# Another split of the first loads over two queues, parameters loaded last, and five operations for the Strassen sums

**Trace summary.** One profiled execution on the slowest core, in us unless ns is written; L12 is line 12 of the kernel. 1 busy time (PEld: TensorE's weight loads), 2 busy tenths in 40 slices (PEclk: granted clock), 3 DMA queues, 4 the chain that ended last, 5 costly groups with the idle time before them and its releaser, 6 DMA issues.

```text
span 116.0 us, 1355 instructions
## 1 busy us (share of the span) xinstructions
PE 111.0 (96%) x531; PEld 91.1 (79%) x531; DVE 103.2 (89%) x115; ACT 63.1 (54%) x61; POOL 0.2 (0%) x4
## 2 busy tenths in 40 slices
PE   7999999997999999999999999999999998999981
PEld 7888888885888888888888888888888876888850
DVE  0567896899999999999999999999999999999742
ACT  4459871699912998069609931990490697200000
POOL 0000000000000000000000000000000000000000
PEclk9999999999999999999999999999999999999999
DMA  3999999999779694895948567583920000000000
GB/s 61 419 392 417 418 354 431 427 424 434 335 229 420 261 328 147 339 427 184 388 98 357 169 282 215 245 286 166 339 113 0 0 0 0 0 0 6 0 0 1
DMA packets 4198, 26.44 MB, mean 228 GB/s; under 512 B 732, under 2 KB 992, under 8 KB 2144
## 3 DMA queue, kind: packets, MB, share of 16 engines
q1 hardware_dynamic: 4048, 26.22, 58.9%
q10 hardware_dynamic: 144, 0.13, 0.3%
HBM read 26.35 MB, written 0.00 MB: 227 GB/s over the span
## 4 chain that ended last, share of the span: by engine, by line
DVE 56%; PE 14%; DMA 14%; issue 12%; ACT 1%; SPq 1%; DVEq 0%
DVE lo L239 22%; DMA raw<-features 14%; DVE lo L302 10%; PE x_acc L351 9%; DVE sums L284 7%; DVE lo L305 5%; DVE sums L293 4%; DVE sums L289 4%; DVE sums L281 2%; PE q L390 2%; DVE sums L287 1%; PE x_acc L390 1%; PE q L460 1%; ACT hi L200 1%; SPq L172 1%
## 5 line engine op out<-in xcount | busy, mean ns | idle before, releaser
L239 DVE TENSOR_TENSOR lo<-raw,hi 128x2560 fp32r<-128x2560 f32 (+6 forms) x37 | 53.1, 1468 | 2.5 <-ACT hi L200 2.2
L200 ACT ACTIVATE hi<-raw 128x1280 fp32r<-128x1280 f32 (+5 forms) x45 | 44.8, 1054 | 7.8 <-DMA raw<-features 7.8
L351 PE MATMUL x_acc<-lo,hi 128*128 128x512 f32 x104 | 33.3, 389 | 0.0
L351 PE MATMUL x_acc<-hi 128*128 128x512 f32 (+1 forms) x106 | 30.4, 388 | 0.1
L351 PE MATMUL x_acc<-hi,lo 128*128 128x512 f32 x104 | 30.1, 389 | 0.0
L229 ACT ACTIVATE hi<-sums 128x1536 fp32r<-128x1536 f32 x7 | 10.4, 1492 | 26.5 <-DVE sums L291 26.5
L351 PEld LDWEIGHTS x_acc<-hi 128*128 128x128 f32 x106 | 19.9, 190 | 4.4 <-DVE hi L243 0.4
L351 PEld LDWEIGHTS x_acc<-lo,hi 128*128 128x128 f32 x104 | 19.5, 188 | 4.1
L351 PEld LDWEIGHTS x_acc<-hi,lo 128*128 128x128 f32 x104 | 19.4, 188 | 4.0
L302 DVE TENSOR_TENSOR lo<-sums,hi 128x1536 fp32r<-128x1536 f32 x7 | 12.3, 1750 | 0.0
L390 PE MATMUL q<-hi 128*128 128x512 f32 x28 | 8.8, 395 | 1.3 <-DVE lo L305 1.3
(11 more groups left out here) (34 smaller groups left out, 51.9 us busy)
## 6 DMA issues: line engine op xcount, KB each, us to landing
raw<-features SPq DMA_DIRECT2D x16, 1280.0 KB, 5.6
raw<-features SPq DMA_DIRECT2D x7, 640.0 KB, 8.6
raw<-features SPq DMA_DIRECT2D x2, 256.0 KB, 3.5
par<-params SPq DMA_DIRECT2D x1, 131.0 KB, 11.8
raw<-features ACTq DMA_DIRECT2D x1, 128.0 KB, 3.6
h_bias<-bias_rows SPq DMA_DIRECT2D x2, 0.5 KB
y_bias<-bias_rows SPq DMA_DIRECT2D x1, 0.0 KB
out<-y SPq DMA_DIRECT2D x1, 2.0 KB
```

Source lines behind the costliest of these rows:

```text
L200: act.activation(hi[s][:, cols], raw[r][:, cols], ACT.Copy).then_inc(signal, 1)
L239: dve.tensor_tensor(lo[s][:, cols], raw[r][:, cols], hi[s][:, cols].bitcast(F32), ALU.subtract).then_inc(signal, n)
L351: return pe.matmul(x_acc[b][:, cols], w_part[s][:, at(t, slice(half * P, (half + 1) * P))], x_part[s][:, at(t, x_cols)], start=start, stop ...
```

**Starting point.**

| what | value |
|---|---|
| median of 3 runs | 118.4 us |
| the profiled execution's own time | 117.82 us |
| its span | 116.0 us |
| TensorE busy | 111.0 us (96%) in 531 matmuls |
| VectorE busy | 103.2 us (89%) |
| ScalarE busy | 63.1 us (54%) |
| DMA in | 26.35 MB |
| granted TensorE clock | 1.00 in every stretch |
| `lo` of the sums, 1536 columns (L302), mean of 7 | 1750 ns |
| `lo` of the sums, 1024 columns (L305), mean of 7 | 1218 ns |
| loads of one tile (640 KB), median from issue to landing | 8.6 us |
| load of `par` (131 KB), from issue to landing | 11.8 us |

**Task.**

```python
out1 = white_features @ w_in.T + b_in        # (512, 5120) @ (5120, 256)
out2 = black_features @ w_in.T + b_in
x = clip(concatenate([out1, out2], axis=1), 0, 1)
x = clip(x @ w_h1.T + b_h1, 0, 1)            # 512 -> 32
x = clip(x @ w_h2.T + b_h2, 0, 1)            # 32 -> 32
return x @ w_out.T + b_out                   # 32 -> 1
```

**Patch.** The three pieces of tile 0 are all issued by SyncE. Tile 1 is issued by ScalarE, after a one-column activation that brings its table load forward. The loads of the parameters and of the three bias rows are issued after all feature loads. The columns of `sums` are laid out anew, so that two of the six VectorE operations become one; ScalarE makes the high part of the sums in two equal halves instead of 1536 and 1024 columns, and VectorE the low part in one operation of 2560 columns instead of two.

```diff
--- before.py
+++ after.py
@@ -35,10 +35,9 @@
 
 
 A11, A21, B12, B11, A12, A22, B22, B21 = columns(P, P, 512, 512, P, P, 512, 512)
-SC, SA, SB, SD, D1, D3, D2, D4 = columns(P, P, P, P, 512, 512, 512, 512)
+SC, D1, SB, D2, SA, D3, SD, D4 = columns(P, 512, P, 512, P, 512, P, 512)
 
 PLAIN = (A11, slice(B11.start, B21.stop))
-SUMS = (slice(0, D3.stop), slice(D2.start, D4.stop))
 
 
 def build(nc, features, params, bias_rows, out):
@@ -131,6 +130,7 @@
         pair_loaded = [sem(f"pair_loaded{s}") for s in range(RAW_SLOTS)]
         params_loaded = sem("params_loaded")
         biases_loaded = sem("biases_loaded")
+        table_loaded = sem("table_loaded")
         first_hi = sem("first_hi")
         first_w_hi = sem("first_w_hi")
         first_lo = sem("first_lo")
@@ -167,16 +167,11 @@
 
         @block.sync
         def _(sp):
-            for part in (0, 2):
-                cols = FIRST_PARTS[part]
+            for part, cols in enumerate(FIRST_PARTS):
                 sp.dma_start(raw[0][:, cols], pair_dram[0, :, cols]).then_inc(first_loaded[part], 16)
-            for n in range(1, RAW_SLOTS * TC):
+            for n in range(2, RAW_SLOTS * TC):
                 p, t = divmod(n, TC)
                 sp.dma_start(raw[p][:, at(t, ALL)], pair_dram[p, :, at(t, ALL)]).then_inc(tile_loaded[n - 1], 16)
-            sp.dma_start(par[:, :], params).then_inc(params_loaded, 16)
-            sp.dma_start(h1_bias[:, :], bias_rows[0, 0:P].rearrange("(p c) -> p c", c=1)).then_inc(biases_loaded, 16)
-            sp.dma_start(h2_bias[:, :], bias_rows[0, P:2 * P].rearrange("(p c) -> p c", c=1)).then_inc(biases_loaded, 16)
-            sp.dma_start(y_bias[:, :], bias_rows[0, 2 * P:2 * P + quarters].rearrange("(p c) -> p c", c=1)).then_inc(biases_loaded, 16)
 
             for p in range(RAW_SLOTS, pairs):
                 s = p % RAW_SLOTS
@@ -188,13 +183,21 @@
                     sp.wait_ge(plain_lo, 2 * strassen.index(p - RAW_SLOTS) + 2)
                 sp.dma_start(raw[s][:, :], pair_dram[p]).then_inc(pair_loaded[s], 16)
 
+            sp.dma_start(par[:, :], params).then_inc(params_loaded, 16)
+            sp.dma_start(h1_bias[:, :], bias_rows[0, 0:P].rearrange("(p c) -> p c", c=1)).then_inc(biases_loaded, 16)
+            sp.dma_start(h2_bias[:, :], bias_rows[0, P:2 * P].rearrange("(p c) -> p c", c=1)).then_inc(biases_loaded, 16)
+            sp.dma_start(y_bias[:, :], bias_rows[0, 2 * P:2 * P + quarters].rearrange("(p c) -> p c", c=1)).then_inc(biases_loaded, 16)
+
             sp.wait_ge(y_ready, 1)
             sp.dma_start(out_dram, y[:, :]).then_inc(y_stored, 16)
             sp.wait_ge(y_stored, 16)
 
         @block.scalar
         def _(act):
-            act.dma_start(raw[0][:, WHITE_1], pair_dram[0, :, WHITE_1]).then_inc(first_loaded[1], 16)
+
+            act.activation(h2_act[:, 0:1], zeros[:, 0:1], ACT.Copy).then_inc(table_loaded, 1)
+            act.wait_ge(table_loaded, 1)
+            act.dma_start(raw[0][:, at(1, ALL)], pair_dram[0, :, at(1, ALL)]).then_inc(tile_loaded[0], 16)
 
             def high_part(s, r, cols, signal):
                 act.activation(hi[s][:, cols], raw[r][:, cols], ACT.Copy).then_inc(signal, 1)
@@ -222,13 +225,13 @@
                         high_part(part_slots[p][0], r, at(t, ALL), hi_ready)
                 else:
                     plain, summed = part_slots[p]
-                    made = 6 * strassen.index(p)
+                    made = 5 * strassen.index(p)
                     for cols in PLAIN:
                         high_part(plain, r, cols, plain_hi)
+                    act.wait_ge(sums_made, made + 3)
+                    act.activation(hi[summed][:, 0:D2.stop], sums[:, 0:D2.stop], ACT.Copy).then_inc(sums_hi, 1)
                     act.wait_ge(sums_made, made + 5)
-                    act.activation(hi[summed][:, SUMS[0]], sums[:, SUMS[0]], ACT.Copy).then_inc(sums_hi, 1)
-                    act.wait_ge(sums_made, made + 6)
-                    act.activation(hi[summed][:, SUMS[1]], sums[:, SUMS[1]], ACT.Copy).then_inc(sums_hi, 1)
+                    act.activation(hi[summed][:, D2.stop:D4.stop], sums[:, D2.stop:D4.stop], ACT.Copy).then_inc(sums_hi, 1)
 
             act.wait_ge(pairs_used, last_s + 1)
             act.activation(q1_copy, q1[:, :], ACT.Copy).then_inc(q1_copied, 1)
@@ -269,27 +272,24 @@
                 else:
                     plain, summed = part_slots[p]
                     k = strassen.index(p)
-                    made = 6 * k
+                    made = 5 * k
                     x = raw[r]
                     by_tile = x[:, :].rearrange("p (t n) -> p t n", t=TC)
                     apart = B22.start - B11.start
                     b11_b22 = x[:, B11.start:B11.start + 2 * apart].rearrange("p (u v) -> p u v", u=2)[:, :, 0:batch]
                     b12_twice = x[:, B12].rearrange("p (u v) -> p u v", u=1).broadcast_to([P, 2, batch])
                     if k:
-                        dve.wait_ge(sums_lo, 2 * k)
+                        dve.wait_ge(sums_lo, k)
                     dve.wait_ge(pair_loaded[r], loads(p))
-                    dve.tensor_tensor(sums[:, SC.start:SA.stop].rearrange("p (u v) -> p u v", u=2),
-                                      x[:, A11.start:A21.stop].rearrange("p (u v) -> p u v", u=2),
+                    by_half = sums[:, :].rearrange("p (u v) -> p u v", u=2)
+                    dve.tensor_tensor(by_half[:, :, SC], x[:, A11.start:A21.stop].rearrange("p (u v) -> p u v", u=2),
                                       by_tile[:, :, A21], ALU.subtract).then_inc(sums_made, 1)
-                    dve.tensor_tensor(sums[:, D1.start:D3.stop].rearrange("p (u v) -> p u v", u=2), b11_b22,
-                                      b12_twice, ALU.add).then_inc(sums_made, 1)
-                    dve.wait_ge(sums_made, made + 1)
-                    dve.tensor_tensor(sums[:, SB], x[:, A11], sums[:, SA], ALU.subtract).then_inc(sums_made, 1)
+                    dve.tensor_tensor(by_half[:, :, D1], b11_b22, b12_twice, ALU.add).then_inc(sums_made, 1)
                     dve.wait_ge(sums_made, made + 2)
-                    dve.tensor_tensor(sums[:, D2], sums[:, D1], x[:, B22], ALU.add).then_inc(sums_made, 1)
+                    dve.tensor_tensor(sums[:, SB.start:D2.stop], sums[:, SC.start:D1.stop], x[:, A22.start:B22.stop],
+                                      ALU.add).then_inc(sums_made, 1)
                     dve.wait_ge(sums_made, made + 3)
                     dve.tensor_tensor(sums[:, SD], x[:, A12], sums[:, SB], ALU.subtract).then_inc(sums_made, 1)
-                    dve.wait_ge(sums_made, made + 4)
                     dve.tensor_tensor(sums[:, D4], sums[:, D2], x[:, B21], ALU.add).then_inc(sums_made, 1)
 
                     if slots_free_at[p]:
@@ -297,12 +297,9 @@
                     dve.wait_ge(plain_hi, 2 * k + 2)
                     for cols in PLAIN:
                         low_part(plain, r, cols, plain_lo)
-                    dve.wait_ge(sums_made, made + 6)
-                    dve.wait_ge(sums_hi, 2 * k + 1)
-                    dve.tensor_tensor(lo[summed][:, SUMS[0]], sums[:, SUMS[0]], hi[summed][:, SUMS[0]].bitcast(F32),
-                                      ALU.subtract).then_inc(sums_lo, 1)
+                    dve.wait_ge(sums_made, made + 5)
                     dve.wait_ge(sums_hi, 2 * k + 2)
-                    dve.tensor_tensor(lo[summed][:, SUMS[1]], sums[:, SUMS[1]], hi[summed][:, SUMS[1]].bitcast(F32),
+                    dve.tensor_tensor(lo[summed][:, :], sums[:, :], hi[summed][:, :].bitcast(F32),
                                       ALU.subtract).then_inc(sums_lo, 1)
 
 
@@ -400,7 +397,7 @@
                 seven(q1, lo, A11, hi, B11, plain, plain, stop=last)
                 seven(c11, lo, A12, hi, B21, plain, plain)
                 pe.wait_ge(sums_hi, 2 * k + 2)
-                pe.wait_ge(sums_lo, 2 * k + 2)
+                pe.wait_ge(sums_lo, k + 1)
                 for w_part, x_part in ((hi, hi), (hi, lo), (lo, hi)):
                     starts = first and w_part is hi and x_part is hi
                     stops = last and w_part is lo
```

**Estimate beforehand.** The prediction took TensorE (96% busy) and VectorE to bound the kernel closely. From 118.4 us it took 1.6 us of waits and added a 1.1 to 1.7 us stall: 118.0 us, range 117.1 to 118.9.

**After the run.** Change in run time: +2.4%.

The changed kernel took 121.44 us (median of 6 runs) against 118.45 us for the kernel before in the same rounds: ratio 1.0243, 95% interval 1.0199 to 1.0287. It is slower by about 3 us. The ratio and its interval leave out the changed kernel's longest execution, 123.18 us, which counts as slow; the other five took 120.72 to 122.18 us. The profiled execution took 121.07 us with a span of 119.3 us, against 116.0 us.

What follows compares the result with a forecast made beforehand.

Steps and rivals of the forecast that it cites:

- The landing of tile 1: Start of the kernel: tiles 1 and 2 both land near 8.0 to 8.6 us, stalling TensorE 1.1 to 1.7 us.
- The sum: Whole kernel: 118.4 us less 1.6 us of waits plus a 1.1 to 1.7 us stall, about 118.0 us.
- The strongest way to the other side: Start: tile 1, issued last, lands near 9.2 us behind more of the other queue; a 2.3 us stall makes 119.1 us.
- The sums: VectorE's Strassen pairs: one low part of 2560 columns instead of two saves about 0.1 us in each of seven pairs.
- Late parameters: Load of pair 4: without parameter and bias loads ahead, it lands near 19.6 us, not 20.79, which gives 1.1 us.
- waits that would go: TensorE's two waits for VectorE's `lo` sums, at pair 4 and the last Strassen pair: without them about 1.6 us shorter.

**Why the prediction was wrong.**

The forecast was 118.0 us in a range of 117.1 to 118.9, faster more likely than slower. The kernel went from 118.45 to 121.44 us. The main cause is tile 1's load on ScalarE's queue behind the table load: it reaches the 16 DMA engines together with tiles 2 to 7 on SyncE's queue, lands after tile 2, which is needed later, and TensorE stops for it. With this one load moved, tile 0 loaded as before, and the late parameters and five sums in both, the kernel took 121.79 instead of 118.70 us.

- **The landing of tile 1: this step failed, by its size.** The prediction let the DMA engines keep their rate and the two queues share evenly, so that tiles 1 and 2 would both land at 8.0 to 8.6 us and TensorE would stop for 1.1 to 1.7 us. They did land almost together, but at 11.0 and 10.7 us; tile 1 was used at 10.98 us (6.41 before), and TensorE paused for 2.34 us there and 2.12 us before it, 4.5 us together. The sum left two things out. The engines were slower: 248 GB/s from 4 to 7 us, for 398 before. And the split was not even throughout: tile 1 had 0.40 of 0.74 MB up to 7 us and 0.24 of 1.48 MB from 7 to 11 us.
- **What the second queue costs of it.** With tile 1 on SyncE's queue right behind tile 0, at almost the same time of issue (2.12 for 2.25 us) and a rate as low, tile 1 was used at 9.04 us and the kernel took 119.75 us: by these two traces 1.9 us of the delay, and by the medians 1.7 us of the time, belong to the second queue. Sharing is shown: with SyncE holding tile 2 back until tile 1 had landed, tile 1 was there at 7.28 us. A late start is shown as well: in the kernel in which only tile 1 had moved, its load was issued at 2.68 us, moved nothing from 4 to 6 us while tile 2 came in at full rate, then had 0.66 of 1.62 MB until 10 us. By the Trainium skill, DMA: Bandwidth & Descriptors, section Queues, rings and completion order, each DMA engine goes round-robin over the queues that have work for it, a packet at a time. That both queues move bytes in the same stretch agrees with it; no run here shows how much an engine takes from one queue before it turns to the other.
- **The strongest way to the other side pointed the right way, and its 119.1 us was too mild.** It took tile 1 to land near 9.2 us, behind more of the other queue.
- **Tile 0: missed.** No delay was priced for its third piece. It was used at 7.20 us, where before it followed the second piece at once; this made the 2.12 us pause. With all early loads on SyncE's queue it was used at 5.91 us, and the kernel took 119.75 us, 1.05 us above the same kernel with the old loads. With its second piece on ScalarE's queue again it was on time, but tile 1 alone then stopped TensorE for 3.40 us.
- **The clock: missed.** With the new loads of tiles 0 and 1 alone, after a pause of 3.19 us, the granted clock went to 0.50 (1.2 GHz) for over 3 us, and eight matmuls began 0.42 instead of 0.23 us apart. Of the changed kernel's executions those with a mean granted clock of 1.00 took 120.72, 121.07 and 121.2 us, those with 0.98 took 121.69 and 122.18 us: about 0.9 us more. In the one whose trace is read here (121.07 us) the clock stayed at 1.00, so its 3.3 us of longer span hold nothing of this. By the Trainium skill, Advanced Engine Details and Errata, section Clock Domains, the clock of TensorE's array is gated to 1.2 GHz when it is idle. The level agrees with the 0.50 seen here; with the new loads alone it came about 1 us after the matmuls had started again, with only tile 1 moved shortly before they did.
- **The sums: wrong sign.** The prediction saw that each operation now follows the one it needs, and still counted 0.1 us saved in each pair from the single low part. Measured, a pair took 0.11 us longer: 0.18 us more in the sums, because dependent operations don't overlap, and 0.07 us less in the low part. From the load of pair 4 to the last low part of the sums VectorE took 76.27 instead of 75.49 us.
- **Late parameters: the gain was not there, the second step that failed.** The parameters and biases standing between tile 7 and pair 4 were to be worth 1.1 us. They are 0.13 MB, 0.3 us at 412 GB/s. From tile 7 to pair 4 it took 4.31 us before and 3.71 us with the new loads of tiles 0 and 1 alone, parameters early in both; with the parameters late it took 3.08 us (tile 1 issued at 0.74 us), 3.70 us (the old loads) and 4.63 us (the changed kernel). So the gap doesn't follow the parameters. Nor does it follow the time at which pair 4's load is issued: at 13.45 us in the changed kernel, but at 12.80 us where only tile 1 had moved, with a gap of 3.4 us. What sets it stays open; in all of them the engines moved 412 GB/s or more in the gap.
- **The sum.** The prediction took 1.6 us off for waits that would go and put 1.1 to 1.7 us on for the stall. With parameters and sums changed alone nothing was gained: 118.70 us, ratio 1.0018 (0.999 to 1.0046). In the changed kernel 0.85 us of waiting went, and 4.5 us of pauses came, less 0.6 us of an earlier start.

The account closes on VectorE's side: pair 4 is taken up 2.46 us later (23.25 for 20.79), the chain from there is 0.78 us longer, and TensorE, which waits 0.44 us for its end, is 3.24 us late in a span that grew by 3.3 us. It closes on TensorE's side as well: 4.5 us of new pauses, 0.6 us earlier first product (4.08 for 4.69 us), 0.85 us less waiting for the sums (0.44 for 1.29 us), about 3.0 us. Both engines were near the limit before, and both are now.

What stays open is why the DMA engines moved only 290 to 297 GB/s from 3 to 10 us when the second queue was empty in the first 2 us (the changed kernel, the one with the new loads alone, and the one with tile 1 on SyncE), and 403 to 410 GB/s when it was used at 0.7 us for tile 1 or, with only tile 1 moved, for a piece of tile 0. Those runs separate it from the sharing, but don't explain it. The old order of loads gave 373 GB/s in one trace, with tile 1 used at 8.22 us, and 410 in another, with 6.41 us; each kernel was traced once, so differences of 2 us in a landing are not sure by themselves, and the times of the kernels carry the argument.

**What to carry to other kernels.**

A second queue is no priority. Here a single transfer on it finished behind one or two that were needed later, unless it was issued clearly before them; in the order of use on one queue it came 1.9 us earlier. Price an early stall with what follows it: here a pause of TensorE of over 3 us also cost half the clock for about 3 us, and every tile behind the first came later too. Before counting on a gain from moving small loads, work out their bytes at the measured rate: 1.1 us were forecast where 0.3 us were to be had. Fewer operations on a busy in-order engine are no gain when each then needs the one just ahead; here six, each at least one operation away from what it needs, were 0.18 us quicker than five of which two follow directly on it.

**What was unexpected about the hardware.**

- Tile 1, 640 KB on the second queue, issued 1.0 us behind a tile on the first, moved nothing from 4 to 6 us while the engines worked at 420 GB/s, and landed at 10.3 us; issued at 2.25 us with the first queue held back, it landed at 7.28 us.
- With everything early on one queue the engines were 91% busy from 3 to 10 us at 290 GB/s; with the second queue in use from 0.7 us they reached 373 to 410 GB/s.
- Holding the later loads back until tile 1 had landed left the DMA engines empty: their rate was 0 in the stretch from 7 to 8 us and 92 GB/s in the next, and tile 2 was used 4.0 us after its issue.
- With tile 1 ahead of the table load, matmuls from 7 to 10 us began 0.43 us apart though the record of the granted clock reads 1.00 there. So the spacing of matmuls is to be read beside the clock.
